# Making a graph network's result rows from a stored table during the last two convolutions instead of in the dense stage

### Which function is being tuned?

```python
def reference(x, src, dst, edge_attr_128, edge_type_8, ...):       # x 50000x128, 25000 edges
    h = relu(layernorm(x))
    # relational layers: messages only along the edges, a dense product for every node
    h1 = relu(h @ sw1 + agg1 + h) + b1
    x = x + (h1 @ sw2 + agg2 + b2)
    h = relu(layernorm(x))
    for W, b in ((W0, b0), (W1, b1), (W2, b2)):                    # act and residual: first two
        agg = segment_sum(h[src] + edge_attr_128, dst)
        h = (agg @ W + b) * inv_sqrt_deg  [+ h, relu]
    return x + h
```

### Which lines change?

The dense stage no longer makes and stores the result rows; the transposed copy there moves from ScalarE to VectorE, and 8 of its 96 index gets move to the second relational layer. Convolution 4 (33 groups, one every 6 tiles) and convolution 5 (65 groups, one every 3 tiles) load the table of pairs again, transpose the first half, take the ReLU, multiply by sw2, add x and a constant, and store result rows. ScalarE issues these loads and stores. All scatters of convolution 5 stand behind all gathers and behind the last of these stores; finished rows wait in the `state` tile. The PSUM rings of both convolutions have 2 buffers instead of 3.

```diff
-EARLY_GETS = 96
+EARLY_GETS = 88
+PXR = 3
+NODE_GROUPS = {4: (0, 33, 6), 5: (33, 98, 3)}
...
-                        nc.vector.tensor_tensor(tiles(res[:, r2, :]), x2[:, r2, :, :], each(self.gb[2]), ALU.add).then_inc(res_set, 1)
...
+                        nc.vector.tensor_copy(h0t[:, r1, :], t1[r1][:, :]).then_inc(h0t_set, 1)
...
-                        nc.scalar.activation(h0t[:, s, :], t1[s][:, :], ACT.Copy).then_inc(h0t_set, 1)
...
+            PS = 2 if with_nodes else 3
...
+            NODE_T, NODE_RELU, NODE_SUM, NODE_OUT, NODE_STORE = 5, 6, 7, 8, 9
...
-                for n in range(TILES + PUT):
-                    if n < TILES:
-                        gather(n)
-                    if last_layer and n >= PUT:
-                        scatter(n - PUT)
+                for n in range(TILES):
+                    gather(n)
                 if last_layer:
+                    for i in range(2):
+                        pool.wait_ge(node_stored[i], 16 * ((PER_LAYER - i + 1) // 2))
+                    for n in range(TILES):
+                        wait_for(pool, scattered[n % RING], 16 * (n // RING))
+                        scatter(n)
...
+                    q = node_at(t, NODE_OUT)
+                    if q is not None:
+                        v.wait_ge(node_summed, q + 1)
+                        wait_for(v, node_stored[q % 2], 16 * (q // 2))
+                        nc.vector.tensor_tensor(node_out[:, q % 2, :, :], node_p[:, :, :],
+                                                self.node_bias[:, None, :].broadcast_to([P, DG, P]), ALU.add).then_inc(node_set, 1)
...
+                def load_nodes(q):
+                    wait_for(act, node_summed, q - PXR + 1)
+                    act.dma_start(node_px[:, q % PXR, :, :].rearrange("p k c -> p (k c)"), node_rows(self.px_table, q)
+                                  ).then_inc(node_loaded[q % PXR], 16)
...
+                    q = node_at(t, NODE_RELU)
+                    if q is not None:
+                        act.wait_ge(node_turned, q + 1)
+                        wait_for(act, node_summed, q - 1)
+                        nc.scalar.activation(node_h[:, q % 2, :, :], node_t[:, :, :], ACT.Relu).then_inc(node_relu, 1)
+                    q = node_at(t, NODE_STORE)
+                    if q is not None:
+                        act.wait_ge(node_set, q + 1)
+                        act.dma_start(node_rows(self.out, q), node_out[:, q % 2, :, :].rearrange("p k c -> p (k c)")
+                                      ).then_inc(node_stored[q % 2], 16)
+                        if q + PXR - 1 + 0 < PER_LAYER:
+                            load_nodes(q + PXR - 1)
...
+                    q = node_at(t, NODE_T)
+                    if q is not None:
+                        pe.wait_ge(node_loaded[q % PXR], 16 * (q // PXR) + 16)
+                        wait_for(pe, node_relu, q)
+                        for k in range(DG):
+                            last = nc.tensor.transpose(node_t[:, k, :], node_px[:, q % PXR, k, 0:P], self.ident[:, :])
+                        last.then_inc(node_turned, 1)
+                    q = node_at(t, NODE_SUM)
+                    if q is not None:
+                        pe.wait_ge(node_relu, q + 1)
+                        wait_for(pe, node_set, q)
...
+                        nc.tensor.matmul(node_p[:, :, :], self.ident[:, :], node_px[:, q % PXR, :, P:2 * P], start=True, stop=False)
+                        for k in range(DG):
+                            last = nc.tensor.matmul(node_p[:, k, :], node_h[:, q % 2, k, :], self.sw2[:, :],
+                                                    start=False, stop=(k == DG - 1))
+                        last.then_inc(node_summed, 1)
```

More of the change, by code:

```diff
@@ L48 @@
 GROUPS = TILES // U
-PS = 3
+PXR = 3
+NODE_GROUPS = {4: (0, 33, 6), 5: (33, 98, 3)}
 PART = 4
-PUT = 8
 HALF = TILES // 2
@@ L145, in build @@
             self.sw2 = sb("sw2", [P, P])
-            self.w1 = sb("w1", [P, R, P])
-            self.w2 = sb("w2", [P, R, P])
             self.gw = [sb(f"gw{i}", [P, P]) for i in range(3)]
@@ L151, in build @@
             self.b2 = sb("b2", [P, P])
+            self.node_bias = sb("node_bias", [P, P])
             self.gb = [sb(f"gb{i}", [P, P]) for i in range(3)]
@@ L165, in build @@
             self.h2_stored = [nc.alloc_semaphore(f"h2_stored{i}") for i in range(7)]
-            self.res_stored = [nc.alloc_semaphore(f"res_stored{i}") for i in range(7)]
             self.slots_got = [nc.alloc_semaphore(f"slots_got{i}") for i in range(RING)]
@@ L174, in shared @@
                     return front.enter_context(nc.sbuf_tensor(name, shape, dt))
+                self.w1 = shared("w1", [P, R, P])
+                self.w2 = shared("w2", [P, R, P])
                 self.src_early = shared("src_early", [P, len(EARLY_TILES), P])
@@ L207, in dense_and_slots @@
             h2 = sb("h2_ring", [P, 7, W])
-            res = sb("res_ring", [P, 7, W])
             x = sb("x_ring", [P, XRING, DG, 2 * P])
@@ L263, in dense_and_slots @@
                 sem("d_t1"), sem("d_h0t"), sem("d_p1"), sem("d_t2"), sem("d_h1t"), sem("d_p2"))
-            x2_set, stats2_set, mv2_set, h2_set, res_set, shift_set, p1_out_set = (
-                sem("d_x2"), sem("d_stats2"), sem("d_mv2"), sem("d_h2"), sem("d_res"), sem("d_shift"), sem("d_p1_out"))
+            x2_set, stats2_set, mv2_set, h2_set, shift_set, p1_out_set = (
+                sem("d_x2"), sem("d_stats2"), sem("d_mv2"), sem("d_h2"), sem("d_shift"), sem("d_p1_out"))
             px_stored = [sem(f"px_stored{i}") for i in range(XRING)]
-            h2_stored, res_stored, slots_got = self.h2_stored, self.res_stored, self.slots_got
+            h2_stored, slots_got = self.h2_stored, self.slots_got
             slots_put = [sem(f"slots_put{i}") for i in range(RING)]
@@ L333, in step @@
                                      ).then_inc(px_stored[g % XRING], 16)
[L334 to L342, removed]
+                    g = at(it, j, STORE2)
+                    if g is not None:
+                        s = (j - STORE2) % 7
+                        wait_for(sp, h2_set, g + 1)
+                        sp.dma_start(node_rows(self.h2_table, g), h2[:, s, :]).then_inc(h2_stored[s], 16)
                 for t in range(D + DRAIN):
@@ L408, in step @@
                         nc.vector.reciprocal(rstd[:, e, parts[0]:parts[-1] + 1], std[:, e, parts[0]:parts[-1] + 1]).then_inc(rstd_set, 1)
+                    h = at(it, j, H0T)
+                    if h is not None:
+                        r1 = (j - H0T) % 2
+                        wait_for(v, t1_done, h + 1)
+                        wait_for(v, p1_done, h - 1)
+                        nc.vector.tensor_copy(h0t[:, r1, :], t1[r1][:, :]).then_inc(h0t_set, 1)
                     h = at(it, j, H1T)
@@ L444, in step @@
                     if q is not None:
-                        wait_for(v, res_stored[r2], 16 * used(it, j, LN2, 7))
-                        nc.vector.tensor_tensor(tiles(res[:, r2, :]), x2[:, r2, :, :], each(self.gb[2]), ALU.add).then_inc(res_set, 1)
                         wait_for(v, stats2_set, q + 1)
@@ L697, in relational_first @@
                 sem("agg_done"), sem("carry"), sem("h"))
-            sems += self.h2_stored + self.res_stored + self.slots_got + [self.count_stored]
+            sems += self.h2_stored + self.slots_got + [self.count_stored]
             ctx.callback(self.free, sems)
@@ L740, in _ @@
                     pool.wait_ge(self.h2_stored[s], 16 * DGROUPS // 7)
-                    pool.wait_ge(self.res_stored[s], 16 * DGROUPS // 7)
                 for n in range(TILES):
@@ L1237, in conv @@
             agg_t = sb("agg_t", [P, U, P])
-            out_h = sb("out_h", [P, RING, P])
+            out_h = sb("out_h", [P, RING, P]) if not last_layer else None
+            with_nodes = layer > 3
+            PS = 2 if with_nodes else 3
             t_ps = [ctx.enter_context(nc.psum_tensor(f"c{layer}_t_ps{i}", [P, 512], F32)) for i in range(PS)]
             p_ps = [ctx.enter_context(nc.psum_tensor(f"c{layer}_p_ps{i}", [P, 512], F32)) for i in range(PS)]
+            if with_nodes:
+                node_px = sb("node_px", [P, PXR, DG, 2 * P])
+                node_h = sb("node_h", [P, 2, DG, P])
+                node_out = sb("node_out", [P, 2, DG, P])
+                node_t = ctx.enter_context(nc.psum_tensor(f"c{layer}_node_t", [P, DG, P], F32))
+                node_p = ctx.enter_context(nc.psum_tensor(f"c{layer}_node_p", [P, DG, P], F32))
+                b1_bc = sb("b1_bc", [P, P]) if layer == 4 else None
             shift_ps = ctx.enter_context(nc.psum_tensor(f"c{layer}_shift_ps", [P, PART, P], F32))
@@ L1254, in conv @@
                 sem("bias_kept"))
+            node_loaded = [sem(f"node_loaded{i}") for i in range(PXR)]
+            node_stored = [sem(f"node_stored{i}") for i in range(2)]
+            node_turned, node_relu, node_summed, node_set, b1_spread, bias_product, bias_part = (
```

(65 more changed lines are left out.)

### What does the profiler show before the change?

How to read it: one execution, slowest core, us unless ns; L and a number is a source line. 1 busy time by engine, 2 the same in 40 slices (tenths; PEclk the granted TensorE clock), 3 DMA queues, 4 the chain that set the end, 5 groups by cost and what they waited for, 6 DMA issues and landing times. The chain is left out here.

```text
span 2435.8 us, 42533 instructions
## 1 busy us (share of the span) xinstructions
PE 1807.3 (74%) x9807; PEld 1513.3 (62%) x9807; DVE 1787.6 (73%) x6881; ACT 1255.2 (52%) x3557; POOL 1732.2 (71%) x1779
## 2 busy tenths in 40 slices
PE   5888889699999988999999946665666544444443
PEld 4766677588888877888888835554555433333332
DVE  6988999788888877988999957776777533333333
ACT  5999999644444435777777734443444311111110
POOL 7777777677777777777544167776777677777777
PEclk9999999899999998999999976776767655555555
DMA  9999998666656673545555369886888533333332
GB/s 205 250 287 280 333 390 302 235 204 205 203 204 205 204 242 112 206 168 204 179 206 189 116 208 284 274 275 215 268 264 263 197 100 96 99 98 91 98 99 66
DMA packets 301097, 494.85 MB, mean 203 GB/s; under 512 B 50032, under 2 KB 184370, under 8 KB 300852
## 3 DMA queue, kind: packets, MB, share of 16 engines
q1 hardware_dynamic: 235842, 389.02, 48.2%
q0 software_dynamic: 59648, 100.53, 14.6%
q10 hardware_dynamic: 5362, 2.57, 0.6%
HBM read 275.70 MB, written 218.99 MB: 203 GB/s over the span
## 5 line engine op out<-in xcount | busy, mean ns | idle before, releaser
L1357 DVE TENSOR_TENSOR_SCAN c_agg_t<-joins,c_agg_t,c_t_ps 128x128 f32<-128x128 uint8 x585 | 279.0, 477 | 433.0 <-PE c_t_ps L1417 426.5
L1415 PE MATMUL c_t_ps<-ident,state 128*128 128x128 f32 x588 | 243.2, 414 | 469.5 <-DMA state<-h_table,slot_idx 372.1
L1395 ACT ACTIVATE c_shift_ps<-gb,isd_col 128x128 f32<-128x128 f32 x588 | 187.5, 357 | 660.7 <-DVE c_res L1366 657.1
L1295 POOL DMA_INDIRECT state<-h_table,slot_idx x392 | 375.5, 958 | 143.7 <-issue 100.4
L1415 PEld LDWEIGHTS c_t_ps<-ident,state 128*128 128x128 f32 x588 | 106.8, 182 | 566.6 <-DMA state<-h_table,slot_idx 451.4
L921 PE MATMUL r_y_ps<-w,r_ht_masked 128*128 128x256 f32 x1568 | 375.5, 383 | 14.0 <-DVE r_msg L848 13.5
L1207 PE MATMUL r_y_ps<-w,r_ht_masked 128*128 128x256 f32 x1568 | 372.2, 381 | 0.3 <-DVE r_msg L1114 0.3
L1424 PE MATMUL c_p_ps<-gw,c_agg_t 128*128 128x128 f32 x1176 | 335.2, 382 | 14.3 <-DVE c_out_h L1377 14.0
L921 PEld LDWEIGHTS r_y_ps<-w,r_ht_masked 128*128 128x128 f32 x1568 | 284.7, 192 | 49.6 <-issue 18.2
L1207 PEld LDWEIGHTS r_y_ps<-w,r_ht_masked 128*128 128x128 f32 x1568 | 284.3, 191 | 30.7 <-issue 0.5
L1424 PEld LDWEIGHTS c_p_ps<-gw,c_agg_t 128*128 128x128 f32 x1176 | 276.4, 289 | 32.6 <-DVE c_agg_t L1357 17.9
(11 more groups left out here) (141 smaller groups left out, 4274.1 us busy)
## 6 DMA issues: line engine op xcount, KB each, us to landing
px_table<-x_ring SPq DMA_DIRECT2D x98, 512.0 KB, 13.6
c_edge<-in_edge SPq DMA_DIRECT2D x84, 448.0 KB
x_ring<-in_x SPq DMA_DIRECT2D x98, 256.0 KB
result<-res_ring SPq DMA_DIRECT2D x98, 256.0 KB
h_table<-h_ring SPq DMA_DIRECT2D x98, 256.0 KB, 9.7
pair_bc<-pairs SPq DMA_DIRECT2D x56, 448.0 KB
dst_bc<-dst_f SPq DMA_DIRECT2D x56, 448.0 KB, 6.0
px_table<-pair SPq DMA_DIRECT2D x28, 896.0 KB, 4.2
```

The costliest lines, as they stand in the source:

```text
L1295: pool.indirect_dma_start(state[:, n, :], None, source[:, :], bass.IndirectOffsetOnAxis(ap=idx[:, n:n + 1], axis=0)).then_inc(gathered[n % ...
L1357: nc.vector.tensor_tensor_scan(along(agg_t[:, a, :], n), along(self.joins[:, n * P:(n + 1) * P], n), along(t_ps[s][:, 0:P], n), agg_t[:, p ...
L1395: nc.scalar.activation(shift_ps[:, n % U % PART, :], bias[:, :], ACT.Copy, scale=self.isd_col[:, n:n + 1]).then_inc(shift_set, 1)
L1415: nc.tensor.matmul(t_ps[s][:, 0:P], state[:, n, :], self.ident[:, :], start=True, stop=False, is_transpose=True)
```

### How fast was the old version?

| what | from the profile |
|---|---|
| median of three runs; profiled execution | 2437.62 us; 2437.53 us, span 2435.8 us |
| dense stage: first issue of GpSimd to the end of its last (344 issues) | 6.4 to 464.6 us |
| first gather of convolution 4, of convolution 5 | 1669.4 us, 1926.1 us |
| convolution 4: one gather and the gap behind it | 0.944 + 0.305 us |
| last nine scatters, alone: start to start | 1.27 us |
| 300 to 360 us: ScalarE, VectorE busy; TensorE clock; DMA share, GB/s | 60.0, 59.8 of 60 us; 1.00; 1.06, 391 |
| 1680 to 1740 us (convolution 4): TensorE, VectorE, DMA share | 40.1, 45.7 of 60 us; 0.74 |
| 2100 to 2160 us (convolution 5): TensorE, VectorE, DMA share | 26.6, 20.5 of 60 us; 0.33 |

### What happened to the run time?

Change in run time: +5.4%.

The changed kernel takes 2571.93 us against 2439.95 us for the kernel before (medians of four runs each): a ratio of 1.0542, interval 1.0504 to 1.0581, about 132 us slower. The profiled execution has a span of 2568.2 us. The forecast was 2468 us with a range of 2412 to 2510: right side, far too small.

A forecast was written before the change was run, and what follows sets the result against it. GpSimd's issuing of indirect transfers was taken to set the pace, with TensorE waiting for late loads in convolution 5. Terms: 2437.6 - 31 + 8 + 58 = 2472 us; predicted 2468 us, range 2412 to 2510.

The forecast's parts named there:

- The mechanism of the loss: Convolution 5: each load, issued behind an earlier group's store and wanted two tiles later, makes TensorE wait; 58 us more.
- the forecast sum: Whole kernel: 2437.6 us, minus 31 for the dense stage, plus 8 for convolution 4, plus 58 for convolution 5: 2472 us.
- The turn of two groups in the last convolution: Convolution 5: chain from transposes through the next load takes 9.3 us for two groups or six tiles, 1.55 us a tile.
- The load's part: Convolution 5: 512 KB of pairs take 3.7 us to land, plus 1 us behind the store.
- 1 us of the forecast, for the store ahead of the load: Convolution 5: the load of pairs takes 1 us more because it is issued behind a store.
- The rest: Convolution 5, before the load: transposes 0.6 us, ReLU 0.7, sum 2.1, bias 0.7, hand-offs 0.5 as an estimate.
- Gathers of the last convolution: Convolution 5: waits for loads stretch the gathers over 196 tiles to 304 us, 58 more than before.
- Gap before the scatters: Convolution 5: some 12 us pass between the gathers and the scatters.
- Order of gathers and scatters: Convolution 5: gathers alone 245 us, scatters alone 250, some 12 us between: no loss against 510 us.
- Convolution 4: Convolution 4: 33 groups over 196 tiles, eight tiles from load issue to use; 8 us allowed for busier transfer queues.
- Dense stage: Dense stage: without VectorE's addition and 8 gets, GpSimd's 336 issues at 1.27 us end near 433 us; about 31 saved.
- should keep up: Dense stage: ScalarE loses a copy and the DMA queues 25 MB of stores, so they were expected to keep pace.

The follow-up runs named there:

- run 13: No run label: the words come from "GpSimd may run 13 tiles ahead of TensorE", where run is a verb; no kernel or time belongs to them.

### Why was the prediction wrong, point by point?

The prediction said slower, by about 30 us, because the last convolution's loads come too late. The measured loss is 132 us. The mechanism of the loss was right; the step that failed most is the length of the turn of dependent steps around these loads. Of the some 97 us by which the forecast sum missed, 76.5 are in the last convolution, 9 each in the dense stage and convolution 4, and 3 in the stages between them.

**Main cause.** In the last convolution ScalarE issues the load of a node group's pairs behind the store of the group two before it, and TensorE needs it two tiles later. TensorE, which executes in order, stands at the transposes until it lands, 98 us in all, and the gathers stand behind TensorE. The stretch of gathers takes 358 us where 196 x 1.25 = 245 are possible. With the load issued four tiles earlier and ahead of the store, from the same three buffers, the stretch took 254 us and the kernel 2467.25 instead of 2571.93 us: about 105 of the 132 us. With the node groups of that convolution left out the kernel took 2424.9 us.

**The turn of two groups in the last convolution: forecast 9.3 us, measured 11.7.** This is the term that missed most. The transposes of the first and the last of the 65 groups start 376 us apart, which makes 11.7 us for two groups. The load's part was right: 4.7 us were forecast, and from its issue to its transposes 4.6 us pass in the mean. That is in part luck, as 1 us of the forecast, for the store ahead of the load, stood on no row. The rest, from one group's transposes to the issue of the load after next, was put at 4.6 us by adding up the durations of single steps and 0.5 us for hand-offs; it took 7.1.

One turn, from 2114.26 us in the changed kernel, shows what was missing; this part took 6.6 us there. Products of other tiles stand on TensorE between the transposes and the group's sum, so 1.5 us passed there where 0.7 was counted for the ReLU. The sum took 2.6 us instead of 2.1, and the issue of the store, 0.4 us ahead of that of the load, was not counted. The wait itself also slowed TensorE: behind 2.29 us of waiting, its granted clock was 0.57 of full speed for 4 us, mostly at the lower level of 1.2 GHz. Over all gathers of this convolution the clock was 0.90, against 0.98 with the loads issued earlier, and the same instructions kept TensorE busy 258 us instead of 226. Spread over the 65 groups that is, as an estimate, up to 1 us in each turn of two. A loop of dependent steps multiplies such errors: 2.4 us too little in each of 32 turns is 77 us.

By the Trainium skill, page "DMA: Bandwidth & Descriptors", section "Anatomy of one DMA — SWDGE (gpsimd) path", a transfer on GpSimd's path takes 2.0 us and its bytes at 436 GB/s; for 512 KB that makes an estimate of 3.2 us. These loads go through ScalarE's queue beside other traffic, and those that TensorE waited for in the last convolution took 3.4 to 6.9 us, so the measurement decides.

**Gathers of the last convolution: forecast 304 us, measured 358. Gap before the scatters: forecast 12 us, measured 33.** Both misses, 54 and 21 us, come from that turn. GpSimd may run 13 tiles ahead of TensorE, and a TensorE that lags uses all of that: when the last gather was issued, more than a dozen tiles and the node groups among them were still to be done. So a part of TensorE's lag falls behind the gathers, and the forecast gap had none of it. Without node groups the gap was 0.3 us, with earlier loads 24. (By the forecast's own terms the stage is 304 + 12 + 250 = 566 us, 56 more than before; it entered 58.)

**Order of gathers and scatters: forecast no loss, measured a gain.** With no node groups in its way, the new order took 497 us instead of 510. This step held, and was a little pessimistic.

**Convolution 4: forecast 8 us, measured 17.** Its gathers keep GpSimd's pace, but the idle time in front of the next layer's first gather grew from 12.2 to 27.7 us: here, too, TensorE and VectorE end behind GpSimd. The DMA share from 1690 to 1880 us was 1.00, against 0.82 before. What share of the 17 us the node work, the fuller queues and the smaller PSUM rings have was not separated; in convolution 5 without node groups the smaller rings left the gathers at 1.25 us a tile.

**Dense stage: forecast 31 us saved, measured 22.** GpSimd did what was said: its gets fell from 1096 to 943 ns when VectorE's addition went, and its last issue ended at 432.4 us against the forecast 433. But the next stage began at 448.4 us, after 16 us in which GpSimd waited. The step that failed is that GpSimd's issues set the pace here and the other engines "should keep up". Before the change VectorE was busy 59.8 and ScalarE 60.0 of 60 us, and VectorE's last work of the stage ended at 466.1 us, 1.6 us behind GpSimd's last issue; VectorE got a copy of 0.64 us for an addition of 0.67. In the changed kernel it was busy 382 of 390 us and ended at 444.3 us, 12 us behind GpSimd. Nor was VectorE the only bound: with the copy put back on ScalarE, ScalarE was busy 387 of 390 us and the next stage began at 449.3 us. Whichever of the two engines has the copy is full, and their work ends the stage, not GpSimd's.

**What is left with early loads: 28 us.** The kernel with earlier loads is still 1.1% slower than before. Its dense stage saves 20 us, but the stages up to convolution 4 take 3 us more than before, convolution 4 24 us and convolution 5 22 us; in the latter, 24 us are the gap in front of the scatters.

### What carries over to other kernels?

A prefetch distance counts from the place in the program where the load is issued to the place where it is used, not in buffers: three buffers, with the load written behind the store of an earlier group, left two tiles of lead, 2.5 us, for a transfer of 4.6 us. Sum up the loop that comes back to the load, with landing time under the new load, hand-offs and the other work of in-order engines, and compare it with the pace that it must keep. Work moved under an engine that has slack is free only if its own chain keeps that pace, and the lag that it leaves comes due at the next barrier. A landing time is to be taken from the stage that it is used for: a median over the kernel can be that of another stage.

### What did the runs show of the hardware that wasn't expected?

Here a late load cost twice. TensorE's granted clock was 0.57 of full speed from 2114.2 to 2118.2 us, just behind a wait of 2.29 us for a load, and 0.54 from 2032.6 to 2036.3 us behind one of 3.48 us; after both it was back at 1.00. The two products that add x took 1.68 us in the first of these stretches and 1.02 us in the next group. With the loads issued earlier TensorE waited for none, and the clock was 0.98 over the gathers, against 0.90.

The landing time of a 512 KB load was longer where the queues were fuller. With the dense stage's copy put back on ScalarE, both convolutions as in the changed kernel, the trace has 32 landings: 11 in convolution 4, with a median of 6.7 us and a DMA share of 1.00 (1690 to 1880 us), and 21 in convolution 5, with a median of 4.6 us and a share of 0.73 (1924 to 2283 us). The two stages differ in more than that, so the cause is not shown.

VectorE's additions of two SBUF tiles slow GpSimd's issues: 1.43 us for an issue beside such an addition, 0.94 to 0.97 without; when they were taken out, the mean fell from 1096 to 943 ns, though VectorE got a copy from PSUM of 639 ns in exchange. The Trainium skill, page "VectorE: DVE Perf Modes", section "Two Vector instructions with no wait between them", calls the interface through which VectorE reads its second SBUF input shared with GpSimd; the trace agrees with that.

ScalarE's recorded durations are not a price: its 128x128 activations in the dense stage had a mean of 480 ns with the copy on VectorE and about 767 ns with the copy on ScalarE, with the same instruction and shape. The 268 records of one such line add up to 205 us there and cover 129 us, so they overlap, and the engine's load is better read from busy time in a window.
